# A filtered leaky ReLU on eight cores: four images to a phase of TensorE in place of two

## The diff under test

A phase of TensorE holds four images. Its up part is up_cols(m), the first halves of up_rows of m+4 and m+5, up_cols(m+1), the second halves of these, up_cols(m+2), the first halves of m+6 and m+7, up_cols(m+3), and their second halves. The down part is four down_cols and four down_rows. z, p_rows and x_sum have four buffers each. In the steady loop VectorE moves the last two banks of y of every image (ScalarE did this for odd images), copies one a in four, and does each leaky ReLU in one instruction, except that of the first image of a phase. p and o lie in other banks, and SyncE's loads and stores are ordered anew. The first and last phases have an order of their own.

```diff
-    SUMS = 2
-    PAIRS = IMAGES // 2
-    TURN = 2
+    SUMS = 4
+
+    QUAD = 4
+    QUADS = IMAGES // QUAD
+    assert QUADS * QUAD == IMAGES
...
-        z = [sb(f"z{i}", [P, UT, UP]) for i in range(2)]
-        p_rows = [sb(f"p_rows{i}", [P, UT, H]) for i in range(2)]
+        z = [sb(f"z{i}", [P, UT, UP]) for i in range(QUAD)]
+        p_rows = [sb(f"p_rows{i}", [P, UT, H]) for i in range(QUAD)]
...
             def move_y(m, i, moved):
 
                 act.wait_ge(y_made, 2 * m + i + 1)
-                reached(act, p_made, 2 * (m - 1))
-                nc.scalar.activation(z[m % 2][:, 2 * i:2 * i + 2, :], y_ps[:, 2 * i:2 * i + 2, :], ACT.Copy,
+                reached(act, p_made, 2 * (m - 3))
+                nc.scalar.activation(z[m % QUAD][:, 2 * i:2 * i + 2, :], y_ps[:, 2 * i:2 * i + 2, :], ACT.Copy,
                                      scale=GAIN).then_inc(moved, 1)
 
-            def copy_p(m, i):
-                act.wait_ge(p_made, 2 * m + i + 1)
-                reached(act, o_made, m - 1)
-                nc.scalar.copy(p_rows[m % 2][:, 2 * i:2 * i + 2, :], p_bank(m, i)).then_inc(p_copied, 1)
-
-            def copy_o(m):
+            def copy_p(m):
+                for i in range(2):
+                    act.wait_ge(p_made, 2 * m + i + 1)
+                    reached(act, o_made, m - 3)
+                    nc.scalar.copy(p_rows[m % QUAD][:, 2 * i:2 * i + 2, :], p_bank(m, i)).then_inc(
+                        first_p_copied if m % QUAD == 0 else p_copied, 1)
...
+            for q in range(1, QUADS - 1):
+                m = QUAD * q
                 move_y(m, 0, y_first_moved)
-                copy_a(m + 2)
-                copy_a(m + 3)
-                for half in range(2):
-                    move_y(m + 1, half, odd_moved[half])
-                copy_o(m - 2)
-                copy_o(m - 1)
-                for half in range(2):
-                    copy_p(m, half)
-                for half in range(2):
-                    copy_p(m + 1, half)
-
-
-            move_y(IMAGES - 2, 0, last_even_moved)
-            copy_o(IMAGES - 4)
-            copy_o(IMAGES - 3)
-            for half in range(2):
-                move_y(IMAGES - 1, half, odd_moved[half])
-            for half in range(2):
-                copy_p(IMAGES - 2, half)
+                move_y(m + 1, 0, y_first_moved)
+                copy_a(m + 4)
+                move_y(m + 2, 0, y_first_moved)
+                move_y(m + 3, 0, y_first_moved)
+                copy_a(m + 6)
+                copy_a(m + 7)
+                for i in range(QUAD):
+                    copy_o(m - QUAD + i, o_copied)
+                for i in range(QUAD):
+                    copy_p(m + i)
...
+            def copy_a(m):
+
+                dve.wait_ge(a_made, m + 1)
+                reached(dve, y_made, 2 * (m - 3))
+                nc.vector.tensor_copy(a_sb[m % 4][:, :, :], a_banks(m)[:, :, :]).then_inc(a_copied[m % 2], 1)
+
             def move_y(m):
 
                 dve.wait_ge(y_made, 2 * m + 2)
-                reached(dve, p_made, 2 * (m - 1))
-                nc.vector.tensor_scalar(z[0][:, 2:4, :], y_ps[:, 2:4, :], GAIN, None, ALU.mult).then_inc(y_second_moved, 1)
+                reached(dve, p_made, 2 * (m - 3))
+                nc.vector.tensor_scalar(z[m % QUAD][:, 2:4, :], y_ps[:, 2:4, :], GAIN, None, ALU.mult).then_inc(y_second_moved, 1)
 
...
+            def leaky_of(m):
+
+                if m % QUAD == QUAD - 1:
+                    dve.wait_ge(o_made, m - QUAD)
+                else:
+                    dve.wait_ge(y_made, 2 * m + 3)
+                leaky(m, 0, 4).then_inc(z_made[m % QUAD], 1)
...
+            for q in range(1, QUADS - 1):
+                m = QUAD * q
                 move_y(m)
...
+                f_second(2 * q + 3)
+                move_y(m + 1)
+                copy_a(m + 5)
+                move_y(m + 2)
+
+                dve.wait_ge(y_made, 2 * m + 3)
+                leaky(m, 0, 2)
+                move_y(m + 3)
+                leaky(m, 2, 4).then_inc(z_made[0], 1)
+                for i in range(1, QUAD):
+                    leaky_of(m + i)
+                if 2 * q + 5 < C:
+                    f_first(2 * q + 4)
+                    f_second(2 * q + 4)
+                    f_first(2 * q + 5)
...
-            def up_rows_pair(m, p_there=True, y_there=True):
-
-                up_rows_first(m)
-                if p_there:
-
-                    pe.wait_ge(p_copied, 2)
-                up_rows_first(m + 1, ((p_copied, 2),) if p_there else ())
-                if y_there:
-
-                    pe.wait_ge(y_first_moved, 1)
-                up_rows_second(m, ((y_first_moved, 1),) if y_there else ())
+            def up_rows_pair(m, even_used=(), odd_used=()):
+
+                up_rows_first(m, even_used)
+                up_rows_first(m + 1, odd_used)
+                up_rows_second(m)
                 up_rows_second(m + 1)
...
+            def down_rows(m, used=()):
+
+                pe.wait_ge(z_made[m % QUAD], 1)
+                for free in used:
+                    pe.wait_ge(*free)
+                down_product(p_bank(m, 0), (0, 1), z[m % QUAD], ((z_made[m % QUAD], 1), *used)).then_inc(p_made, 1)
+                down_product(p_bank(m, 1), (2, 3), z[m % QUAD]).then_inc(p_made, 1)
 
             def down_cols(m, used=()):
-                down_product(o_bank(m), range(HT), p_rows[m % 2], used).then_inc(o_made, 1)
-
-            def up_pair(m):
-
-                up_cols(m, (p_copied, 2), None)
-                up_rows_pair(m + 2)
-                up_cols(m + 1, None, (y_second_moved, 1))
-
-            def down_pair(m):
-
-                pe.wait_ge(a_copied, 2)
-                down_cols(m - 2, ((a_copied, 2),))
+                down_product(o_bank(m), range(HT), p_rows[m % QUAD], used).then_inc(o_made, 1)
+
+            y_first = (y_first_moved, 1)
+            y_second = (y_second_moved, 1)
+
+            def up_quad(m):
+
+                up_cols(m, (p_copied, 4), None)
+
+                up_rows_first(m + 4, ((p_copied, 2),))
+                up_rows_first(m + 5)
+                up_cols(m + 1, y_first, y_second)
+                up_rows_second(m + 4)
+                up_rows_second(m + 5)
+                up_cols(m + 2, y_first, y_second)
+
+                up_rows_first(m + 6, ((a_copied[0], 1),))
+                up_rows_first(m + 7, ((a_copied[1], 1),))
+                up_cols(m + 3, y_first, y_second)
+                up_rows_second(m + 6)
+                up_rows_second(m + 7)
+
+            def down_quad(m):
+
+                pe.wait_ge(y_first_moved, 1)
+                down_cols(m - 4, (y_first,))
+                down_cols(m - 3)
+                pe.wait_ge(y_second_moved, 1)
+                down_cols(m - 2, (y_second,))
                 down_cols(m - 1)
-                down_rows_even(m)
-                down_rows_odd(m + 1)
+
+                down_rows(m, ((a_copied[0], 1),))
+                down_rows(m + 1, ((a_copied[1], 1),))
+
+                down_rows(m + 2, ((o_copied, 4), (first_p_copied, 2)))
+                down_rows(m + 3)
...
-            with pe.Fori(0, PAIRS // TURN - 1):
-                for j in range(1, 1 + TURN):
-                    up_pair(2 * j)
-                    down_pair(2 * j)
...
+            with pe.Fori(0, QUADS - 2):
+                up_quad(QUAD)
+                down_quad(QUAD)
```

More of the change, by code:

```diff
@@ L154, in filtered_lrelu_kernel @@
         a_made = sem("a_made")
-        a_copied = sem("a_copied")
+        a_copied = [sem(f"a_copied{i}") for i in range(2)]
         y_half = [sem(f"y_half{i}") for i in range(2)]
@@ L159, in filtered_lrelu_kernel @@
         y_second_moved = sem("y_second_moved")
[L160 to L163, removed]
+        image_3_moved = sem("image_3_moved")
+        z_made = [sem(f"z_made{i}") for i in range(QUAD)]
         p_made = sem("p_made")
         p_copied = sem("p_copied")
+        first_p_copied = sem("first_p_copied")
         o_made = sem("o_made")
-        o_copied = [sem(f"o_copied{i}") for i in range(2)]
-        last_even_moved = sem("last_even_moved")
-        last_z_made = sem("last_z_made")
+        o_copied = sem("o_copied")
+        late_o_copied = sem("late_o_copied")
         last_p_made = sem("last_p_made")
@@ L181, in p_bank @@
         def p_bank(m, i):
-            banks = a_ps if m == IMAGES - 2 else p_ps if m % 2 else y_ps
-            return banks[:, i, :].rearrange("p (t h) -> p t h", t=2)
+            bank = y_ps[:, 2 + i, :] if m == 3 else (a_ps, p_ps, y_ps, a_ps)[m % QUAD][:, i, :]
+            return bank.rearrange("p (t h) -> p t h", t=2)
         def last_p_bank(tile):
-            return (p_ps if tile < 2 else y_ps)[:, tile % 2, 0:H]
+            return (a_ps if tile < 2 else p_ps)[:, tile % 2, 0:H]
         def o_bank(m):
-            bank = p_ps[:, m % 2, :] if m < IMAGES - 2 else y_ps[:, 2, :]
+            if m < IMAGES - 2 * QUAD:
+                bank = y_ps[:, m % QUAD, :]
```

(270 more changed lines are left out.)

9 lines of the change are left out of this document (3 added, 6 removed).

## The computation

```python
# x: (2, 512, 256, 256) float32
coord = grid of xx, yy in [-1, 1]
x = x + sin(einsum('oc,chw->ohw', W, coord) + b)[None]
# filtered leaky ReLU, separable, 12 taps
out = x + bias[None, :, None, None]
out = fir(out, 2 * up_filter, up=2)      # rows, then columns: 256x256 -> 512x512
out = leaky_relu(out, 0.2) * sqrt(2)
out = fir(out, down_filter, down=2)      # rows, then columns: 512x512 -> 256x256
```

## Baseline

| | |
|---|---|
| median of 3 runs | 794.51 us (794.03 to 799.65) |
| the profiled execution | 798.45 us, its slowest core's span 796.9 us |
| spans of the eight cores | 788.0 to 796.9 us |
| PE busy | 774.8 us (97%) |
| PEld busy | 747.9 us (94%) |
| DVE busy | 501.8 us (63%) |
| ACT busy | 530.1 us (67%) |
| POOL busy | 171.0 us (21%) |
| chain that ended last | PE 94% |

### One profiled run, no edit

The page is one execution under the profiler, slowest core; times in us unless marked ns, Lnnn a source line. Parts: engine busy times, 40 slices in busy tenths (PEclk is TensorE's granted clock), DMA queues, the critical chain, the costliest instruction groups (busy, mean ns, idle before and its releaser), DMA issues.

```text
span 796.9 us, 42630 instructions; the slowest of 8 cores (788.0 to 796.9 us)
## 1 busy us (share of the span) xinstructions
PE 774.8 (97%) x18462; PEld 747.9 (94%) x18462; DVE 501.8 (63%) x672; ACT 530.1 (67%) x714; POOL 171.0 (21%) x151
## 2 busy tenths in 40 slices
PE   6699999999999999999999999999999999999998
PEld 5589999999999999999999999999999999999997
DVE  7465756756756756766756766756766766765764
ACT  2466766766766766766766766766766766766764
POOL 7212122122122122122122122122122122122120
PEclk9999999999999999999999999999999999999999
DMA  3523443453453443443453443443343353453412
GB/s 77 113 70 101 98 131 100 99 132 97 101 132 99 99 132 98 100 131 102 96 132 101 97 132 103 95 132 100 98 132 106 93 132 102 96 132 104 94 53 81
DMA packets 85698, 84.13 MB, mean 106 GB/s; under 512 B 3925, under 2 KB 85654, under 8 KB 85654
## 3 DMA queue, kind: packets, MB, share of 16 engines
q1 hardware_dynamic: 85424, 83.56, 41.2%
q10 hardware_dynamic: 230, 0.14, 0.1%
HBM read 49.92 MB, written 33.76 MB: 105 GB/s over the span
## 4 chain that ended last, share of the span: by engine, by line
PE 94%; DMA 2%; issue 2%; ACT 1%; SPq 0%; DVE 0%; ACTq 0%; DVEq 0%
PE p_ps L658 31%; PE y_ps L589 31%; PE y_ps L658 15%; PE a_ps L589 9%; PE p_ps L589 7%; DMA f_rows<-trig_dram 1%; DMA down_band_dram<-down_taps_split 0%; ACT z L375 0%; DMA trig_dram<-trig 0%; DMA up_band_dram<-zeros 0%; DMA up_band_dram<-in_up_filter_dram 0%; DVE z L527 0%; PE a_ps L773 0%; PE p_ps L753 0%; SPq L230 0%
## 5 line engine op out<-in xcount | busy, mean ns | idle before, releaser
L527 DVE SCALAR_TENSOR_TENSOR z<-z 128x1024 f32<-128x1024 f32 x319 | 312.2, 1012 | 67.9 <-ACT z L375 30.2
L337 POOL TENSOR_TENSOR x_sum<-x_raw,f_sb 128x512 f32<-128x512 f32 x124 | 154.9, 1272 | 593.1 <-DVE f_sb L513 593.1
L589 PE MATMUL y_ps<-up_band,a_sb 64*128 64x133 f32 (+1 forms) x4096 | 268.2, 279 | 2.8 <-ACT a_sb L369 1.7
L589 PEld LDWEIGHTS y_ps<-up_band,a_sb 64*128 64x128 f32 x4096 | 250.0, 188 | 8.0 <-issue 3.5
L375 ACT ACTIVATE z<-y_ps 128x1024 f32<-128x1024 f32 x193 | 190.6, 1023 | 69.6 <-PE y_ps L589 69.4
L522 DVE TENSOR_SCALAR z<-y_ps 128x1024 f32<-128x1024 f32 x63 | 77.2, 1225 | 203.6 <-PE y_ps L589 203.6
L658 PE MATMUL p_ps<-down_band,p_rows 128*64 128x67 f32 x4032 | 134.3, 225 | 1.2 <-issue 1.0
L658 PEld LDWEIGHTS p_ps<-down_band,p_rows 128*64 128x64 f32 x4032 | 125.3, 137 | 9.4 <-issue 1.5
L658 PE MATMUL y_ps<-down_band,z 128*64 128x67 f32 x4032 | 131.2, 223 | 2.3 <-issue 1.6
L658 PE MATMUL p_ps<-down_band,z 128*64 128x67 f32 x4032 | 131.4, 223 | 0.3 <-issue 0.3
L658 PEld LDWEIGHTS y_ps<-down_band,z 128*64 128x64 f32 x4032 | 125.7, 137 | 2.6 <-issue 2.6
(11 more groups left out here) (68 smaller groups left out, 117.6 us busy)
## 6 DMA issues: line engine op xcount, KB each, us to landing
x_raw<-in_x_dram SPq DMA_DIRECT2D x63, 512.0 KB, 4.7
out_dram<-o_out SPq DMA_DIRECT2D x63, 512.0 KB, 3.3
f_rows<-trig_dram SPq DMA_DIRECT2D x62, 256.0 KB, 7.2
x_raw<-in_x_dram SPq DMA_DIRECT2D x2, 256.0 KB, 4.4
out_dram<-o_out SPq DMA_DIRECT2D x1, 256.0 KB, 2.1
trig_dram<-trig SPq DMA_DIRECT2D x1, 128.0 KB, 2.8
out_dram<-o_out ACTq DMA_DIRECT2D x1, 128.0 KB, 1.8
out_dram<-o_out SPq DMA_DIRECT2D x1, 128.0 KB, 2.0
```

The source lines that it names most:

```text
L337: nc.gpsimd.tensor_tensor(x_sum[m % SUMS][:, :, :], x_raw[c % X_BUFFERS][:, n, :, :], f_sb[c % 2][:, :, :], ALU.add).then_inc(x_summed[n], 1)
L527: return nc.vector.scalar_tensor_tensor(banks, banks, SLOPE, banks, ALU.mult, ALU.max)
L589: return nc.tensor.matmul(bank[:, lo:hi], data[rows, g // 2, cols], up_band[rows, start:start + hi - lo], start=first, stop=True, skip_gro ...
```

## Measured

Change in run time: +2.3%.

The four-image kernel takes 813.97 us (median of 4 runs, 811.89 to 817.97), the kernel before 795.76 us in its 4 runs. The ratio is 1.0228, 95% interval 1.0171 to 1.0285. The spans of the eight cores are 801.5 to 816.0 us, where they were 788.0 to 796.9.

The account below looks back on a forecast made before the run. TensorE, 97% busy, bounds the kernel. Four images take 23.86 - 0.35 - 0.64 + 1.5 = 24.4 us, 0.5 more; 30 phases give 15 us, taken as 12: 806 us, 792 to 817 in 8 of 10 cases.

Parts of the forecast that it names:

- Two changes between up and down products: TensorE's chain: two changes of form cost 0.35 us a phase of two images; four-image phases remove one such pair.
- two waits of up_rows for ScalarE's move: Second halves of up_rows: eight matmuls take 0.73 us, not 0.46, awaiting ScalarE; removing both saves 0.64 us per four images.
- the strongest way to a faster kernel: Old gap is TensorE's own first half, moves of y come in time: 1 us saved in each of 30 phases, 766 us.
- each of the three waits: Three up_cols two rounds behind the one before: waits for both moves of y cost about 0.5 us each, 1.5 together.
- 15 by the sum: Loop: 0.5 us more per four images gives 15 us over 30 phases; 12 taken, as weights loaded ahead may absorb some.
- head and tail about cancel: First and last phases outside the steady loop: their effects about cancel, so nothing was added.
- the loop's term: Steady loop of 30 four-image phases: 15 us more by the sum, taken as 12.
- the term set to nothing: Head and tail of the kernel: said to about cancel, no time added.

## Review

### Why the prediction was right about the slowdown, and where it missed

The forecast was 806 us, slower, with a range of 792 to 817; the kernel took 813.97 us where 795.76 were measured for the kernel before. In what follows, up_cols is the product that writes the four banks of y, up_rows the one ahead of it, a round is eight of their matmuls (0.46 us), and a phase is TensorE's turn of up and down products for four images (before: two). VectorE or ScalarE with its move halved moved one of its two banks and left the other out.

**The main cause.** With four images to a phase, three of the four up_cols stand only two rounds (0.92 us) behind the one before, and they write the banks of y that ScalarE (1.02 us) and VectorE (1.22 us) are still moving. Each such up_cols takes 2.29 us where 1.85 is its time without a wait, 1.30 us in a phase of four images. With both moves halved for these three images, all three up_cols took 1.85 us, the phase went from 24.19 to 22.89 us and the kernel to 779.28 us. With VectorE's alone halved they took 2.05 us and the kernel 796.56 us, level with the kernel before (797.23 us beside it). So VectorE's wait is 0.23 us and ScalarE's 0.20 us an up_cols. That it is the distance and not the load on PSUM was shown by putting four rounds ahead of one of them: it took 1.87 us with both moves at full length, and the rounds that now ran beside the moves took 0.46 us each.

**What the change removes.** Two changes between up and down products (0.35 us a phase) and two waits of up_rows for ScalarE's move (0.32 us each) were said to go. They went: every round of up_rows takes 0.46 us after the change, and 24.19 us less the 1.30 of the new waits are 22.89, 0.98 under two old phases of together 23.87. That the old gap ahead of the second halves of up_rows was ScalarE's move, and not TensorE waiting for its own first half, was the point on which the strongest way to a faster kernel (766 us) hung. In the kernel before, with ScalarE's move halved, the gap was gone, the phase fell from 11.93 to 11.61 us, the 58 phases of two images from up_cols(8) to up_cols(124) took 18.8 us less on every core and the kernel 782.62 us. Because the gap was a wait for the move, it came back in front of up_cols in the new order.

The Trainium skill, "TensorEngine Tiling (Array Packing)", section Key Properties, states that a change of tiling mode drains TensorE. The trace agrees in that such a change costs time: behind products of 64 by 128, 64 matmuls of 128 by 64 take 2.06 us and not 1.91, and the other way round 32 take 2.05 us and not 1.85.

**The size of the waits.** The forecast had 0.5 us for each of the three waits, from the end of VectorE's move 1.42 us behind that of up_cols, 0.2 us until TensorE sees it, and the weights of the second round due at 1.13. Measured are 0.44: the move ended at 1.42 as said, but the weights were loaded 0.11 us behind it, and they were due at 1.10. So a phase grew by 0.32 us and not by 0.5. Over the 29 phases between up_cols(8) and up_cols(124) the cores took 9.7 us more, some 10 for all 30, against 12 taken in the forecast (15 by the sum).

**The step that failed.** The forecast set the first and last phases to nothing: "head and tail about cancel." They did not: up to the start of up_cols(8) the mean core took 5.3 us more (75.7 in place of 70.4; 0.3 of it is the loop's), and from up_cols(124) on 1.7 us more, of which two more changes of form are some 0.35. Of the head's 5.3 us, 3.3 were there when up_cols(4) started (48.8 us in place of 45.5), and 2.0 came in the phase behind it, which took 24.1 to 26.0 us on six cores and 30.5 and 32.8 on two. One part is a wait that the new head alone has, 2.2 to 2.3 us on each core: TensorE waits for ScalarE's copy of a of image 7 before it enters the loop, though the next product doesn't read it. On the fastest core (start us, us, engine, line, operation [idle before]):

```profile
43.06 1.01 ACT L384 COPY a_sb<-a_ps 128x1024 f32<-128x1024 f32 x1 [2.19 <-PE a_ps L632]
...
43.97 1.02 ACT L384 COPY a_sb<-p_ps 128x1024 f32<-128x1024 f32 x1
...
45.66 1.54 PE L632 MATMUL y_ps<-up_band,a_sb 64*128 64x133 f32 x22 [2.28 <-PEq L787]
```

With that wait moved behind up_cols(4), up_cols(8) started 2.1 us earlier in the mean of the cores of one execution; but over four runs the mean span was only 0.9 us shorter, where runs of one kernel differ by 1.4 to 1.6, and the slowest core took 813.77 us, no clear change. So this wait stands in the trace, and its share of the 18.2 us is not shown by a run. Another part falls on some cores only: gaps with no releaser in the profile, and a lower clock behind them. The granted clock of 60 to 75 us (span; PE busy and count, clock, DMA share, GB/s) on the slowest and on the fastest core:

```profile
core 6: us, PE busy (x), PEclk, DMA share, GB/s
...
60.00:75.00 15.00, 12.35 (x224) 0.77 0.36 87
...
core 5: us, PE busy (x), PEclk, DMA share, GB/s
...
60.00:75.00 15.00, 15.00 (x415) 1.00 0.43 121
```

The slowest core had a gap of 2.65 us at 62.2 us; then 25 matmuls of up_cols took 3.29 us, and a mean of 0.77 means that nearly half of the stretch ran at 1.2 GHz in place of 2.4. Its first phase of four took 32.8 us, that of the fastest core 24.2. The kernel before had such gaps too, up to 4.05 us, but ended this stage earlier. Why they fell in this phase of the new kernel was not settled by a run, so the cause of this part of the head's loss stays open.

So the direction and the mechanism held, the loop's term was too large by 2 to 5 us, and the term set to nothing was worth nearly 7 in the mean of the cores. The two errors have opposite signs: that they offset each other in part, and so brought the forecast closer than its terms were, was luck. What is left of the miss of 8 us is 1.3 from the base, as the forecast started from 794.51 us, and that the slowest core lost more than the mean one.

### What to carry to other kernels

Longer phases save changes of form and spread small waits, but only if the buffer that each step reuses has time to be emptied. Before products are reordered, set for each bank the time at which the next product's weights are due against the end of the move plus the time until TensorE sees it: here, counted from the end of up_cols, 0.64 and 1.10 us against 0.73 + 0.11 and 1.42 + 0.11. The larger lateness, 0.43 us, is what each up_cols paid. The page's busy share (97% before and after) did not show this loss; the busy time of one group (268.2 to 296.0 us) and the idle time before its weight loads (8.0 to 32.7 us) did. And a longer phase makes a longer head: its waits are to be summed, not set to nothing.

### What was unexpected of the hardware

- In these traces what a wait cost TensorE was about how late the weights were loaded, and the idle time of PE showed less than half of it. In the kernel before, the weights behind ScalarE's move were due at 413.39 and started at 413.69, PE stood idle for 0.05 us, and the round cost 0.32 us. With VectorE's move halved the weights of up_cols(m+1) started at 415.87 where 415.67 was due, its matmuls only 0.11 us late, and it took 2.06 us in place of 1.85.
- TensorE's weight loads started some 0.11 us behind the end of the move that they wait for (ScalarE's at 401.56, loads at 401.67). In the kernel before it was 0.22, where the wait for the move was followed by a second one; no run tests whether that is the cause.
